# Cross-attention with routed experts on one core: x prepared in the context stage, query exponentials behind the turn, sums from TensorE, router on the residual

## What was changed

All of x, as it lies and turned, is loaded in four groups during the context stage and kept; its row statistics (VectorE), its high part (ScalarE) and its low part (GpSimd) are made per batch, for the first batches within the context stage. The second load of x for the residual is gone. All 16 tiles' query products use the split operands; before, the first three used whole float32 ones. The eight exponentials per tile with their sums become a subtraction of the maxima on VectorE ahead of the turn and one exponential where the turned queries were copied; each head's sum comes from a column of ones beside its key-value block. The scaling of the attended rows also gives their sum, and their variance comes from a square on ScalarE. The residual itself is turned for the router, whose weights are centred; the logits are scaled by the row's root afterwards. The preparation of the query and output weights is placed elsewhere, and the stages' lags and orders change. The diff, cut (the engine of each piece is named in a line that begins with #):

```diff
 # on SyncE
-            def x_load(t, p, r):
...
-                sp.dma_start(x_of(xT, t, p), a["xT"][r][:, :, p * P:(p + 1) * P]).then_inc(signal, 16)
-                sp.dma_start(x_of(xs, t, p), a["x"][r][p * P:(p + 1) * P, :]).then_inc(signal, 16)
+            def x_load(g):
+
+                half, two = xT[g // 2], slice(2 * (g % 2), 2 * (g % 2) + 2)
+                sp.dma_start(half[:, two], a["xT"][2 * g:2 * g + 2].rearrange("b q k n -> q b k n")).then_inc(s_xT[g], 16)
+                sp.dma_start(xs[:, 4 * g:4 * g + 4, :],
+                             a["x"][2 * g:2 * g + 2].rearrange("b (s q) h -> q (b s) h", q=P)).then_inc(s_xs[g], 16)
...
+            sp.wait_ge(s_xl, NB)
             w_load(0)
-
-            def xr_load(t, p, r):
-                wait_apart(sp, s_x1, t - 1, s_pass_sp)
-                sp.dma_start(xr[:, p], a["x"][r][p * P:(p + 1) * P, :]).then_inc(s_xr[p], 16)
...
 # on TensorE
+                for k in range(KH):
+                    mm = pe.matmul(mean_o[:, H:H + E], ones, rw[:, k, :], start=(k == 0), stop=(k == KH - 1))
                 mm.then_inc(s_mean, 1)
 
-            steps(NB, [(0, keys), (1, k_turn), (0, values), (1, k_times_v)],
-                  {1: query_mean, 2: bias_row, NB: output_mean})
-
-            Q, O = bank[0:2], bank[2:4]
-            TQ, TO, W, X = bank[4:8]
+            Q = bank[4:6]
+            TQ, TO, W, X = bank[6], bank[3], bank[0], bank[7]
 
             def queries(t, p, r):
                 at_least(pe, s_u, t - 1)
-                if isinstance(t, int) and t < Q_WHOLE:
...
-                        mm = pe.matmul(Q[p][:, :], x_of(xT, t, p)[:, k, :], wq[:, k, :], start=(k == 0),
-                                       stop=(k == KH - 1))
...
             def q_turn(t, p, r):
-                pe.wait_ge(s_qe, t + 1)
+                pe.wait_ge(s_qsub, t + 1)
+                at_least(pe, s_qTs, t)
                 for c in range(C):
                     mm = pe.transpose(TQ[:, c * P:(c + 1) * P], zq[:, p, c * P:(c + 1) * P], ident)
                 mm.then_inc(s_qT, 1)
 
             def attend(t, p, r):
+
                 pe.wait_ge(s_qTs, t + 1)
-                if isinstance(t, int) and t < 2:
-                    pe.wait_ge(s_kv, NB)
+                pe.wait_ge(s_kv, r + 1)
+                at_least(pe, s_os, t)
                 for c in range(C):
-                    mm = pe.matmul(O[p][:, c * P:(c + 1) * P], qT[:, c * P:(c + 1) * P], kv[:, r, c, :],
-                                   start=True, stop=True)
+                    mm = pe.matmul(attended[:, (c // 2) * 512 + (c % 2) * 2 * HS:(c // 2) * 512 + (c % 2 + 1) * 2 * HS],
+                                   qT[:, c * P:(c + 1) * P], kv[:, r, c, :], start=True, stop=True)
                 mm.then_inc(s_o, 1)
...
-            def xn_turn(t, p, r):
-                pe.wait_ge(s_xn, t + 1)
+            def x1_turn(t, p, r):
+                pe.wait_ge(s_x1, t + 1)
...
-            pe.wait_ge(s_kexp, NB)
             pe.wait_ge(s_vs, NB)
-            pe.wait_ge(s_wqc, KH)
-            steps(NT, [(4, o_turn), (0, queries), (7, xn_turn), (3, attend), (2, q_turn), (7, route),
-                           (4, project)])
+            pe.wait_ge(s_keTs, NB)
+            steps(NT, [(5, o_turn), (7, route), (4, attend), (0, queries), (3, q_turn), (6, x1_turn), (5, project)],
+                  {1: output_mean})
...
 # on VectorE
+            def x_stats(b):
+
+                for t in range(2 * b, 2 * b + 2):
+                    dve.wait_ge(s_xs[t // 4], 16)
+                    dve.bn_stats(statx[:, t, :], xs[:, t, :]).then_inc(s_xstat, 1)
...
+                dve.tensor_scalar(epsx[:, 2 * b:2 * b + 2, :], mvx[:, 2 * b:2 * b + 2, 1:2], EPS, EPS, ALU.add, ALU.mult)\
+                   .then_inc(s_eps, 1)
...
-            steps(NB, [(0, k_max), (-1, ctx_split), (1, kv_scale)],
-                  {1: bias_operands, 2: centre_queries, NB - 1: gain_output, NB: centre_output})
+            steps(NB, [(0, k_max), (1, k_sum), (-1, ctx_split), (1, kv_scale)],
+                  {0: bias_operands, 1: centre_queries, 2: lambda: (mean_rows(), gain_output()),
+                   3: lambda: (bias_output(), x_stats(0)), 4: lambda: x_stats(1), 5: lambda: x_stats(2),
+                   6: lambda: x_stats(3), 7: lambda: x_stats(4)})
...
+            def q_sub(t, p, r):
+                dve.wait_ge(s_qmax, t + 1)
+                dve.tensor_tensor(zq[:, p, :].rearrange(heads, d=HD), zq[:, p, :].rearrange(heads, d=HD),
+                                  nqmax[:, p, :].unsqueeze(2).to_broadcast([P, HEADS, HD]), ALU.add).then_inc(s_qsub, 1)
+
             def q_rec(t, p, r):
-                dve.wait_ge(s_qe, t + 1)
-                dve.reciprocal(qrec[:, p, :], qsum[:, p, :]).then_inc(s_qrec, 1)
+
+                dve.wait_ge(s_o, t + 1)
+                dve.reciprocal(qrec[:, p, :].rearrange("q (b h) -> q b h", b=2), O[:, :, :, HD]).then_inc(s_qrec, 1)
 
             def o_scale(t, p, r):
...
-                dve.tensor_tensor(os_[:, p, :].rearrange(heads, d=HD), O[p][:, :].rearrange(heads, d=HD),
-                                  qrec[:, p, :].unsqueeze(2).to_broadcast([P, HEADS, HD]), ALU.mult)\
-                   .then_inc(s_os, 1)
-
-            def o_stats(t, p, r):
+                for b in range(2):
+                    some = slice(b * HEADS // 2, (b + 1) * HEADS // 2)
+                    ins = dve.scalar_tensor_tensor(
+                        out=os_[:, p, :].rearrange(heads, d=HD)[:, some, :], in0=O[:, b, :, 0:HD], scalar=1.0,
+                        in1=qrec[:, p, some].unsqueeze(2).to_broadcast([P, HEADS // 2, HD]),
+                        op0=ALU.mult, op1=ALU.mult, accum_out=osum[:, p, b:b + 1])
+                ins.then_inc(s_os, 1)
+
+            def o_mean(t, p, r):
                 dve.wait_ge(s_os, t + 1)
-                dve.bn_stats(stato[:, p, :], os_[:, p, :]).then_inc(s_ostat, 1)
...
-            steps(NT, [(1, q_var), (5, residual), (0, x_stats), (5, x1_stats), (0, x_aggr), (5, x1_aggr),
-                            (1, q_norm), (0, x_eps), (5, x1_var), (2, q_rec), (-1, x_high), (3, o_scale),
-                            (-1, x_low), (1, q_max), (3, o_stats), (7, take_logits), (3, o_aggr), (3, o_var)],
-                  {NT + 5: lay_table})
+            steps(NT, [(5, residual), (6, take_logits), (5, x1_stats), (0, q_var), (5, x1_aggr), (3, q_rec), (4, o_var),
+                       (3, o_scale), (1, q_max), (3, o_mean), (5, x1_var), (0, q_norm), (1, q_sub)],
+                  {1: centre_output, 4: lambda: x_stats(5), 6: lambda: x_stats(6), 8: lambda: x_stats(7), NT: lay_table})
...
 # on ScalarE
+            def x_high(b):
+                act.wait_ge(s_xT[b // 2], 16)
+                act.activation(xT_hi[:, b], xT[b // 4][:, b % 4], ACT.Copy).then_inc(s_xh, 1)
...
-                  {2: sum_query_rows, NB: centre_query_rows})
+                  {2: lambda: (sum_query_rows(), centre_query_rows(), x_high(0)), 3: wq_high, 4: lambda: x_high(1),
+                   5: lambda: x_high(2), 6: lambda: x_high(3), 7: lambda: x_high(4), 8: lambda: x_high(5)})
...
             def q_exp(t, p, r):
-                act.wait_ge(s_qmax, t + 1)
-                for h in range(HEADS):
-                    part = zq[:, p, h * HD:(h + 1) * HD]
-                    ins = act.activation(part, part, ACT.Exp, bias=nqmax[:, p, h:h + 1],
-                                         accum_out=qsum[:, p, h:h + 1])
-                ins.then_inc(s_qe, 1)
-
-            def qT_copy(t, p, r):
                 act.wait_ge(s_qT, t + 1)
                 at_least(act, s_o, t)
-                act.activation(qT[:], TQ[:, :], ACT.Copy).then_inc(s_qTs, 1)
+                act.activation(qT[:], TQ[:, :], ACT.Exp).then_inc(s_qTs, 1)
+
+            def o_squares(t, p, r):
+                act.wait_ge(s_omean, t + 1)
+                act.activation(osquares[:, p, :], os_[:, p, :], ACT.Square, bias=nomean[:, p, :],
+                               accum_out=osq[:, p, :]).then_inc(s_osq, 1)
...
-            steps(NT, [(2, q_exp), (4, oT_copy), (7, xnT_copy), (0, q_squares), (6, xn_scale),
-                            (2, qT_copy)], {0: wq_high})
+            steps(NT, [(1, q_squares), (8, xn_scale), (5, o_squares), (5, oT_copy), (3, q_exp), (6, x1T_copy)],
+                  {1: lambda: x_high(6), 2: lambda: x_high(7)})
...
 # on GpSimd
+            def x_low(b):
+                pool.wait_ge(s_xh, b + 1)
+                pool.tensor_tensor(xT_lo[:, b], xT[b // 4][:, b % 4], xT_hi[:, b].bitcast(F32), ALU.subtract)\
+                    .then_inc(s_xl, 1)
...
-            steps(NT, [(1, q_root), (1, q_bias), (5, x1_root), (4, x_bias), (3, o_root)], {1: wq_low})
+            steps(NT, [(1, q_bias), (4, o_root), (0, q_root), (5, x1_root)],
+                  {0: lambda: x_low(4), 1: lambda: (x_low(5), x_bias(0)), 3: lambda: x_low(6),
```

(96 more changed lines are left out.)

191 lines of the change are left out of this document (82 added, 109 removed).

## The program it belongs to

```python
x = x + xattn(layernorm(x), ctx)   # 8 heads of 64
#   q = layer_norm(xn @ Wq, g, b); k, v = split(ctx @ Wkv)
#   a learned null row is put ahead of k and of v
#   q = softmax(q, over a head's 64 values) * 8; k = softmax(k, over the 121 rows)
#   out = layer_norm(q @ (k^T v), g, b) @ Wout
x = x + experts(layernorm(x))      # 8 experts, FF 1024
#   xn = rmsnorm(.) * w; probs = softmax(xn @ router_w^T + router_b)
#   each expert takes its 256 tokens of highest probability:
#   fc1 + bias, gelu, fc2 + bias, weighted, scattered, divided by the sum of gates
```

## The kernel as it stood

| | before |
|---|---|
| median of 3 runs | 312.9 us |
| profiled execution, its own time | 313.42 us |
| span of the profile | 311.5 us |
| mean granted TensorE clock | 0.909 |
| TensorE matmul busy | 255.5 us (82%) |
| VectorE busy | 216.6 us (70%) |
| ScalarE busy | 208.5 us (67%) |
| GpSimd busy | 143.9 us (46%) |

### Profiler output for the unedited kernel

The page is one execution under the profiler, slowest core; times in us unless marked ns, Lnnn a source line. Parts: engine busy times, 40 slices in busy tenths (PEclk is TensorE's granted clock), DMA queues, the critical chain, the costliest instruction groups (busy, mean ns, idle before and its releaser), DMA issues.

```text
span 311.5 us, 5758 instructions
## 1 busy us (share of the span) xinstructions
PE 255.5 (82%) x1842; PEld 231.6 (74%) x1842; DVE 216.6 (70%) x655; ACT 208.5 (67%) x676; POOL 143.9 (46%) x162
## 2 busy tenths in 40 slices
PE   3899998498999999999721112899999999999980
PEld 3689985287879898888611112899999999999980
DVE  0666558669999999987557777334979678786530
ACT  1645665578799898997347720376898798989630
POOL 4420000736767768674429943315342545434322
PEclk9999999879999999999975555599999999999996
DMA  6980170022342443422274461002576686723113
GB/s 201 315 253 29 36 269 0 16 68 71 95 139 92 127 128 102 119 70 85 97 282 145 144 248 47 24 12 45 129 222 193 159 300 135 230 47 36 16 21 34
DMA packets 22866, 37.23 MB, mean 120 GB/s; under 512 B 3506, under 2 KB 19250, under 8 KB 20660
## 3 DMA queue, kind: packets, MB, share of 16 engines
q1 hardware_dynamic: 19764, 32.67, 31.9%
q0 software_dynamic: 3072, 4.20, 8.2%
HBM read 30.56 MB, written 6.29 MB: 118 GB/s over the span
## 4 chain that ended last, share of the span: by engine, by line
PE 54%; DVE 30%; issue 4%; POOL 4%; ACT 3%; DMA 2%; DVEq 0%; SPq 0%; POOLq 0%; ACTq 0%
PE bank L684 5%; PE bank L685 5%; PE bank L686 5%; PE bank L701 5%; PE bank L703 5%; PE bank L702 5%; PE bank L474 5%; DVE w_lo L841 3%; DVE hits L955 3%; DVE nqmax L860 3%; DVE stato L877 3%; DVE zq L855 2%; PE bank L512 2%; DVE os L871 2%; PE bank L638 2%
## 5 line engine op out<-in xcount | busy, mean ns | idle before, releaser
L1181 ACT ACTIVATE zq<-zq,nqmax 128x64 f32<-128x64 f32 x128 | 42.7, 335 | 11.6 <-DVE nqmax L860 11.6
L1375 POOL DMA_INDIRECT out_dram<-ys,idx x16 | 27.8, 1737 | 38.0 <-ACT ys L1280 35.9
L1072 DVE TENSOR_TENSOR hm_lo<-hm,hm_hi 128x512 fp32r<-128x512 f32 x32 | 22.0, 691 | 25.9 <-ACT hm_hi L1271 24.2
L701 PE MATMUL bank<-w_lo,hm_hi 128*128 128x256 f32 x128 | 37.4, 293 | 0.5 <-DVE hm_lo L1072 0.5
L684 PE MATMUL bank<-xeT_lo,w_hi 128*128 128x256 f32 x128 | 37.4, 293 | 0.0
L685 PE MATMUL bank<-xeT_hi,w_hi 128*128 128x256 f32 x128 | 37.3, 291 | 0.0
L686 PE MATMUL bank<-xeT_hi,w_lo 128*128 128x256 f32 x128 | 37.2, 291 | 0.0
L1363 POOL DMA_INDIRECT xe<-xn_rows,idx x16 | 18.7, 1171 | 38.7 <-PE bank L666 15.6
L702 PE MATMUL bank<-w_hi,hm_hi 128*128 128x256 f32 x128 | 36.2, 283 | 0.0
L703 PE MATMUL bank<-w_hi,hm_lo 128*128 128x256 f32 x128 | 36.2, 282 | 0.0
L1263 ACT ACTIVATE hm<-bank,b 128x256 f32<-128x256 f32 x64 | 26.9, 471 | 11.3 <-PE bank L686 10.1
(11 more groups left out here) (197 smaller groups left out, 746.6 us busy)
## 6 DMA issues: line engine op xcount, KB each, us to landing
w<-in_w1T_dram SPq DMA_DIRECT2D x4, 1024.0 KB, 4.9
w<-in_w2T_dram SPq DMA_DIRECT2D x4, 1024.0 KB, 5.3
w_odd<-in_w1T_dram SPq DMA_DIRECT2D x4, 1024.0 KB, 5.0
w_odd<-in_w2T_dram SPq DMA_DIRECT2D x4, 1024.0 KB, 5.6
xT<-in_xT_dram SPq DMA_DIRECT2D x16, 128.0 KB, 2.6
xs<-in_x_dram SPq DMA_DIRECT2D x16, 128.0 KB, 2.4
xr<-in_x_dram SPq DMA_DIRECT2D x16, 128.0 KB, 2.5
out_dram<-x SPq DMA_DIRECT2D x16, 128.0 KB, 1.9
```

Source lines behind the costliest of these rows:

```text
L701: pe.matmul(Y[s][:, 0:H], hm_hi[:, f, col], w2_lo[:, p, f, :], start=(f == 0), stop=False)
L1072: dve.tensor_tensor(hm_lo[:, 2 * g:2 * g + 2, :], hm[:, 2 * g:2 * g + 2, :], hm_hi[:, 2 * g:2 * g + 2, :].bitcast(F32), ALU.subtract).then ...
L1181: ins = act.activation(part, part, ACT.Exp, bias=nqmax[:, p, h:h + 1], accum_out=qsum[:, p, h:h + 1])
L1375: pool.indirect_dma_start(out_rows, bass.IndirectOffsetOnAxis(ap=idx[:, e, s:s + 1].bitcast(U32), axis=0), ys[:, p, s, :], None, compute_o ...
```

## A guess before measuring

It took TensorE and VectorE to bind together before, TensorE alone after. 312.9 - 5.5 (earlier first residual) - 5 (from there to the last logit) + 1.5 (context stage, stalls) = 303.9 us, between 298.5 and 310.0.

## Timing with the edit

New time over old: 0.977, so faster.

The changed kernel takes 306.27 us (median of 4, 304.63 to 307.01) against 313.39 us for the kernel before in the same runs: a ratio of 0.977, 95% interval 0.9743 to 0.9796. The profiled execution took 304.63 us with a span of 302.5 us, 9.0 us less than the 311.5 of before.

What follows compares the result with a forecast made beforehand.

Steps and rivals of the forecast that it cites:

- TensorE holds the step at about 5.5 us, and what VectorE saves becomes idle time: Steady query loop: TensorE alone would hold the step at about 5.5 us, most of VectorE's saving becoming idle time.
- The 5.7 us from counting 284 instructions in 45 us: Loop before the change: 284 matmul instructions at 36 a tile are 7.9 tiles, so one step takes 5.7 us.
- About 1.2 us a tile less on VectorE: Query loop: net VectorE work falls about 1.2 us a tile, after adding the subtraction and a second scaling instruction.
- Nearly half of ScalarE's work goes: Query loop: nearly half of ScalarE's work was to go.
- The first residual should come near 69 us, 5 to 6 us earlier: Loop's start: query-weight preparation and mean product move away, bringing the first residual from 74.66 to near 69 us.
- From the first residual to the last logit 5 us less: Loop to its end: 83.9 us becomes 79, from ten steps of 5.5, five of 4.2 and 3 us at the end.
- its allowance: 1.5 us taken back for a context stage that now carries x and for stalls of the new order.
- The slower side: ScalarE and VectorE wait for x's loads; the attended buffer slows steps: 317 us; slower by over 1% given 0.08.
- the single attended buffer: Loop: it ties each tile's product to the last one's scaling, adding 0.5 us to each of 16 steps.

## Review

### Why the prediction was right in direction and range, and which terms were off

**The main cause of the measured gain.** The kernel became 2.3% faster (ratio 0.977, 0.9743 to 0.9796) because the query loop loses less time at its two ends; its steady step is the same. Two parts make it up.

Ahead of the first projection, in the filling of the loop (from the first query product on), TensorE no longer waits for the query weights and no longer runs at the lower clock. With the preparation of the query weights, the mean products and three whole float32 query products put back behind the context stage, the changed kernel takes 311.5 us, ratio 0.9956: of the 2.3% only 0.4% is left. The first projection then starts 6.9 us later, and all that follows is unchanged. So without this part most of the net gain is gone; but it is not a gain over the kernel before by itself, for it pays for a context stage that ends 4.3 us later. The first projection starts at 71.33 us, before at 71.72. In the kernel before, the chain ran over GpSimd's low part of the query weights, and the first of the split query products ran at half pace (start us, us, what):

```profile
56.41 2.45 POOL w_lo L1348 x2
...
62.04 0.77 PE bank L554
62.80 0.43 PE bank L555
...
64.94 1.72 PE bank L570 x8
```

A query matmul takes 0.43 us there and 0.23 us in the steady loop, and the attention product 1.72 us instead of 0.89. The granted clock was 0.50 from 60.00 to 66.00 us, which is the level of 1.2 GHz; ahead of that, between 58 and 60 us, TensorE had been busy 0.02 us of 2. In the changed kernel it is 1.00, the level of 2.4 GHz, throughout the filling.

Behind the first projection the last logit is 8.0 us nearer (78.9 us instead of 86.9), and this holds in the kernel with the late weights too. No run isolates the order and the lags of the stages, so their share is read from the traces and not shown by experiment. 1.4 us is one query product more that the new order does ahead of the first projection, and 1.2 us come in the ten steps from the first projection to the eleventh. Some 2 us come from two steps without a query product, 5.25 and 5.06 us before and 4.16 us now. Before, the chain there ran within one step over VectorE's query norm, GpSimd's bias and VectorE's maxima; now the norm is a step ahead of the bias, and TensorE sets these steps. The kernel before, and the kernel before with VectorE lightened, one exponential per tile and the router on the residual:

```profile
137.02 0.74 DVE zq L855
...
137.83 1.28 POOL zq L1325
...
139.13 0.70 DVE nqmax L860
```

```profile
136.02 0.74 DVE zq L857
...
136.83 1.28 POOL zq L1324
...
138.13 0.69 DVE nqmax L862
```

In the latter the two steps still take 5.26 and 5.01 us, so taking the exponentials away hardly shortened them. Another 2.8 us lie behind the last projection. The router runs three stages behind the projection before and two now, so three logits, 1.8 to 1.9 us apart, remain before and two now:

```profile
151.71 1.84 PE bank L586 x8
...
154.93 0.13 DVE logit L912
...
156.73 0.18 DVE logit L912
...
158.58 0.18 DVE logit L912
```

```profile
146.14 1.74 PE bank L570 x8
...
148.31 0.23 DVE logit L900
...
150.21 0.24 DVE logit L900
```

**"TensorE holds the step at about 5.5 us, and what VectorE saves becomes idle time": right.** The step was 5.57 us and is 5.55 us. (The 5.7 us from counting 284 instructions in 45 us was a little long; start times give the step directly.) The kernel before with some 0.6 us of VectorE's work per tile taken out (the low and high part of x cut to two columns) kept a step of 5.56 us and gained 0.4%; with the eight exponentials as one, and the maxima and sums left out of it, it kept 5.56 us too and gained 0.3%. The busy shares did not say which of two full engines paces; the sum of TensorE's products did: two query triples of 0.23 us each, 1.83 us of projection, 0.89 us of attention and the turns fill the step.

**"About 1.2 us a tile less on VectorE": too large.** Over five full steps, 99.8 to 127.6 us, it is busy 27.26 us before and 23.64 after: 0.7 us a tile. The instruction that adds up the query variance went from 0.16 us to a mean of 0.57, because it now meets GpSimd's work: in the filling it ran from 65.78 to 67.03 us beside a GpSimd product that also ended at 67.03. That cost nothing in the steady loop, where VectorE had idle time, but in the filling two of these, 0.94 and 1.17 us, stand in the chain.

**"Nearly half of ScalarE's work goes": too large.** Over the same five steps it is busy 25.20 us before and 15.62 after, 38% less. TensorE sets the step, so nothing hung on it.

**"The first residual should come near 69 us, 5 to 6 us earlier": missed.** It came at 75.28 us instead of 74.66, and the first projection at 71.33 instead of 71.72. The gain in the filling itself was sized well: without the mean products it is 5.1 us shorter. Two terms were mis-sized. The prediction allowed 1.5 us for the heavier context stage and for stalls together; the context stage alone ends 4.3 us later, 3.0 us of which went when one small VectorE instruction was moved. And it put at nothing the row statistics of two further tiles, which the new order issues on VectorE right before the residual, from 74.11 to 75.28 us.

**"From the first residual to the last logit 5 us less": too small.** It was 83.9 us and is 74.9. Every term of the sum came out smaller: ten steps 53.4 us instead of 55, since the first residual came late and the second followed 4.3 us behind it; five steps without query products 19.3 us instead of 21, the projections of the first three 4.2 us apart as expected and of the last two 3.7 and 3.3; the last turn, copy and router product 2.3 us instead of 3. The reason given, a router that no longer waits and fewer exponentials, is not borne out: the router's part alone (it reads the turned residual, the centring of its weights left out) made the kernel before slower (ratio 1.0038), and one exponential per tile left the stretch from the eleventh to the last projection at 23.4 us. With the lighter VectorE, the single exponential and the router together the kernel before took 310.1 us (ratio 0.9904), so they act together, for less than half of the gain. What the traces show in place of that reason are the norm a step ahead of the bias and the router a stage nearer to the projection, as told above; a run that changes these alone is missing.

**The errors offset one another.** The sum gave 303.9 us; measured were 306.3. In the traces the first residual came 4.6 us later than the sum had it with its allowance, and the way from there to the last logit was 4.1 us shorter. That the total is only 2.4 us off is therefore luck in good part. In the profiled executions the gain was 9.0 us in the span, in the medians 7.1.

**The slower side.** The named risk, that the context stage would be held up, was real but by another mechanism: not loads that come late, but a small VectorE instruction that waited for GpSimd. With that instruction issued at the head of the next batch the kernel took 302.98 us, 0.9669 of before, so about 1% of the time was lost to it. The other half of the risk, the single attended buffer, did not show: TensorE has no gap between 100 and 145 us.

### What to carry to other kernels

Where two engines are both full in a pipelined loop, add up the products of the one whose work cannot be cut; relief of the other is worth what it does at the loop's beginning and end. Look for the one-off preparations between two stages, since the idle time they cause is paid a second time as a slower TensorE clock behind it (0.43 us a query matmul here instead of 0.23). At a pipeline's end, see which stages of one tile follow one another within a single step, and how many stages the last one lags. Before a product is moved to GpSimd, see which small VectorE instructions will fall beside it and what stands in order behind them.

### What the runs showed of the hardware

A VectorE instruction on 128 x 2 elements took 1.28 us beside a GpSimd subtraction of 128 x 512 and 0.17 us apart from it; a scalar_tensor_tensor on 128 x 1 with two inputs in SBUF took 0.144 us at the least and 1.255 at the most in the changed kernel. The key maxima, a reduction that reads PSUM, took 0.66 us in the changed kernel and also where they ran beside GpSimd's product, in the kernel with the small instruction moved, while the minimum of 128 x 4 elements behind it, with two inputs in SBUF, took 0.53 us instead of 0.16 once it was what fell beside GpSimd's product. The Trainium skill, page "SBUF — State Buffer", section "Who interferes with whom", names tensor_scalar in its two-port modes and instructions with two SBUF inputs as those that contend with GpSimd for a shared port pair, and calls the lock exclusive, so that whoever issues second is blocked until the first is done; the trace agrees, with both instructions ending together at 42.97 and 43.00 us. The cost does not shrink with the instruction: the smallest one lost 1.1 us.

Sums over a head from a column of ones beside the key-value block, 130 columns instead of 128, cost TensorE next to nothing: the eight instructions took 0.90 us in the filling against 0.89 before. In the steady loop they took 1.00 us behind the router's product, but the step as a whole did not grow.
